# An edge sort on one core: the two payload numbers of an edge as 16-bit halves of one 32-bit word, and the product's columns shared 6 to 7

### What is the reference?

```python
# 6250 nodes, 206250 edges (sorted by dst), 64 edge types
h = relu(layernorm(x))
x = x + gat(h, src, dst)                       # edge softmax per target node, one pass over the edges
h = relu(layernorm(x))
for _ in range(3):                             # three hops over the edges, grouped by source
    left = agg[src] @ q_w
    right = tanh(edge_emb[edge_type] * agg[dst] @ k_w)
    att = sum(left * right, axis=1)            # softmax per source node follows, weighted sum, norm
    ...
```

### What was edited?

A payload word now holds both numbers as 16-bit halves, each with 2^14 added so that its pattern is that of a normal bf16 number. The product takes the word as one f32 number (a one-hot times a word gives the word or zero); TensorE then reads the product as twice as many bf16 columns, with the slot one-hot in bf16 too. ScalarE makes 6 of the 13 columns by one instruction each, where it made 3 by two each.

```diff
-SHARE = 3
+SHARE = 6
-VALID = 1 << 13
+VALID = 1 << 14
-        payload = arena[:, 5 * COLS:7 * COLS].rearrange("p (c j) -> p c j", j=2)
+        payload = column(5)
+        payload_halves = payload.bitcast(U16).rearrange("p (c j) -> p c j", j=2)
-        slot_hot = work[:, 2 * SC * NB:2 * SC * NB + 2 * SC * CAP].rearrange("p (a c n) -> p a c n", a=2, c=SC)
+        slot_hot = work[:, 2 * SC * NB:2 * SC * NB + SC * CAP].bitcast(BF16).rearrange("p (a c n) -> p a c n", a=2, c=SC)
-        carried = agg_flat[:, 0:4 * SC * NB].rearrange("p (a c j n) -> p a c j n", a=2, c=SC, j=2)
+        carried_flat = agg_flat[:, 0:2 * SC * NB]
+        carried = carried_flat.rearrange("p (a c n) -> p a c n", a=2, c=SC)
+        carried_halves = carried_flat.bitcast(BF16).rearrange("p (a c m) -> p a c m", a=2, c=SC)
...
# gather_runs, TensorE
-                    last = mm(bank[4 + h][0:CAP, 0:2 * NB], slot_hot[:, h, c, :], carried[:, h, c, :, :].rearrange("p j n -> p (j n)"), c == 0, c == SC - 1)
+                    last = mm(bank[4 + h][0:CAP, 0:2 * NB], slot_hot[:, h, c, :], carried_halves[:, h, c, :], c == 0, c == SC - 1)
# carry_share, ScalarE
-                    for j in range(2):
-                        last = nc.scalar.activation(carried[:, h, c, j, :], block_hot[:, h, c, :], ACT.Identity,
-                                                    scale=payload[:, n * SC + c, j:j + 1], bias=nought[:, 0:1])
+                    last = nc.scalar.activation(carried[:, h, c, :], block_hot[:, h, c, :], ACT.Identity,
+                                                scale=payload[:, n * SC + c:n * SC + c + 1], bias=nought[:, 0:1])
# copy_run and the copy of the sums, ScalarE
-                nc.scalar.copy(runs[:, n % 4, :].bitcast(U16).rearrange("p (s j) -> p j s", j=2),
+                nc.scalar.copy(runs[:, n % 4, :].bitcast(BF16).rearrange("p (s j) -> p j s", j=2),
-                nc.scalar.copy(summed[:, n % 2, :, :].rearrange("p j n -> p (j n)"), bank[4 + n % 2][0:CAP, 0:2 * NB]).then_inc(sum_copied, 1)
+                nc.scalar.copy(summed[:, n % 2, :, :], bank[4 + n % 2][0:CAP, 0:2 * NB].rearrange("p (n j) -> p j n", j=2)).then_inc(sum_copied, 1)
# carry, VectorE
-                V.tensor_tensor(carried[:, h, SHARE:, :, :],
-                                block_hot[:, h, SHARE:, :].rearrange("p c (o n) -> p c o n", o=1).to_broadcast([P, SC - SHARE, 2, NB]),
-                                payload[:, n * SC + SHARE:(n + 1) * SC, :].rearrange("p c (j o) -> p c j o", o=1).to_broadcast([P, SC - SHARE, 2, NB]), ALU.mult)
+                V.tensor_tensor(carried[:, h, SHARE:, :], block_hot[:, h, SHARE:, :],
+                                payload[:, n * SC + SHARE:(n + 1) * SC].rearrange("p (c o) -> p c o", o=1).to_broadcast([P, SC - SHARE, NB]), ALU.mult)
```

More of the change, by code:

```diff
@@ L76 @@
 KEEP, RESET, FORGET, TARGET = range(MW)
-assert SC % 2 == 1 and HALF % 2 == 1 and SC * P < MARK and 2 * SC * PAIRS == COLS and SORTED < 1 << 24 and P * COLS == WINDOWS * G and N < MASK and RELS <= 64 and E * 64 + NB < 1 << 24
+assert SC % 2 == 1 and HALF % 2 == 1 and SC * P < MARK and 2 * SC * PAIRS == COLS and SORTED < 1 << 24 and P * COLS == WINDOWS * G and N < MASK and MASK < VALID and RELS <= 64 and E * 64 + NB < 1 << 24
 ALU = mybir.AluOpType
@@ L724, in _ @@
                 both = other_f.bitcast(U16).rearrange("p (c j) -> p c j", j=2)
-                do(T.tensor_copy(both, payload))
+                do(T.tensor_copy(both, payload_halves))
                 scatter_all(1, lambda c: other_f.bitcast(I32)[:, c:c + 1], 16 * SC * PAIRS)
@@ L1250, in signal @@
                 dve.sem_inc(s, 1)
-            for a in (src_i, dst_i, type_i):
+            for a in (src_i, dst_i):
                 V.memset(a[96:P, LASTCOLS:COLS], PADKEY)
+            V.memset(type_i[96:P, LASTCOLS:COLS], 0)
             V.memset(shifted_i[96:P, LASTCOLS - 1:COLS], PADKEY)
@@ L1318, in fields @@
                 elif t == 5:
-                    do(V.tensor_copy(payload[:, :, 0], dst_i))
+                    do(V.tensor_scalar(payload_halves[:, :, 0], dst_i, float(VALID), None, ALU.add))
                 elif t == 7:
@@ L1326, in fields @@
                 elif t == 13:
-                    do(V.tensor_scalar(payload[:, :, 1], spare_i, float(VALID), None, ALU.add))
+                    do(V.tensor_scalar(payload_halves[:, :, 1], spare_i, float(VALID), None, ALU.add))
                 elif t == 14:
```

### Where does the old version spend its time?

One profiled execution on the slowest core, in us unless ns is written; L12 is line 12 of the kernel. 1 busy time (PEld: TensorE's weight loads), 2 busy tenths in 40 slices (PEclk: granted clock), 3 DMA queues, 4 the chain that ended last, 5 costly groups with the idle time before them and its releaser, 6 DMA issues.

```text
span 9490.3 us, 272737 instructions
## 1 busy us (share of the span) xinstructions
PE 7929.3 (84%) x61105; PEld 6877.1 (72%) x61105; DVE 7755.3 (82%) x33672; ACT 7493.0 (79%) x24462; POOL 6751.5 (71%) x6982
## 2 busy tenths in 40 slices
PE   7967777777776888888888888888887888888887
PEld 6856666666665777777776777777776777777776
DVE  8989999999997777777777777777777777777777
ACT  6749999999987777777777777777777777777777
POOL 2447777777775777777776777777776777777775
PEclk9989999999998999999999999999999999999999
DMA  2014444444444555555555555555556555555555
GB/s 69 5 43 108 109 108 108 109 108 108 108 111 138 162 155 162 155 162 155 162 155 175 158 158 159 158 159 159 158 159 173 159 160 156 161 156 161 156 161 149
DMA packets 1143525, 1312.29 MB, mean 138 GB/s; under 512 B 446820, under 2 KB 858554, under 8 KB 1143132
## 3 DMA queue, kind: packets, MB, share of 16 engines
q1 hardware_dynamic: 915270, 852.41, 29.2%
q0 software_dynamic: 226448, 455.12, 19.6%
q10 hardware_dynamic: 1670, 3.16, 0.1%
HBM read 1041.61 MB, written 264.66 MB: 138 GB/s over the span
## 4 chain that ended last, share of the span: by engine, by line
POOL 30%; PE 22%; issue 17%; DMA 16%; DVE 10%; ACT 3%; SPq 1%; POOLq 1%; DVEq 0%; ACTq 0%
POOL arena L753 26%; PE bank L795 17%; DMA arena<-agg_d,arena 12%; POOL agg L753 4%; DMA agg<-feat_d,arena 2%; PE bank L925 2%; DVE agg L1707 2%; DVE agg L1697 2%; ACT arena L1113 1%; PE bank L972 1%; PE bank L957 1%; DVE arena L1806 1%; DMA edges_by_source<-agg,run_at 1%; DVE arena L1687 1%; SPq L544 1%
## 5 line engine op out<-in xcount | busy, mean ns | idle before, releaser
L753 POOL DMA_INDIRECT arena<-agg_d,arena x5124 | 4884.1, 953 | 1720.8 <-issue 1458.1
L1806 DVE TENSOR_TENSOR arena<-arena,bank 128x256 f32<-128x256 f32 x2562 | 1079.1, 421 | 1380.0 <-DMA arena<-agg_d,arena 1159.0
L795 PE MATMUL bank<-arena,agg 128*128 128x129 f32 x10248 | 1753.4, 294 | 304.4 <-ACT agg L1193 297.4
L753 POOL DMA_INDIRECT agg<-feat_d,arena x1708 | 1617.0, 947 | 541.4 <-issue 399.4
L795 PEld LDWEIGHTS bank<-arena,agg 128*128 128x128 f32 x10248 | 1371.7, 195 | 426.9 <-issue 403.1
L1189 ACT ACTIVATE arena<-arena 128x1 f32<-128x1 f32 x2562 | 755.1, 295 | 1161.2 <-DVE arena L1671 1106.1
L795 PE MATMUL bank<-tmp,wide 128*128 128x256 f32 x5124 | 1569.3, 389 | 19.9 <-DMA wide<-left_d 19.9
L795 PE MATMUL bank<-tmp,kw_s 128*128 128x256 f32 x5124 | 1561.6, 387 | 0.7 <-ACT tmp L1201 0.7
L972 PE MATMUL bank<-ident,arena 128*128 128x128 f32 x5124 | 1025.4, 282 | 505.2 <-DVE arena L1806 501.2
L972 PEld LDWEIGHTS bank<-ident,arena 128*128 128x128 f32 x5124 | 691.5, 143 | 931.8 <-DVE arena L1806 713.8
L1184 ACT ACTIVATE arena<-agg,arena 128x256 f32<-128x256 f32 x2562 | 1342.2, 524 | 15.9 <-DVE arena L1799 10.3
(11 more groups left out here) (255 smaller groups left out, 16491.8 us busy)
## 6 DMA issues: line engine op xcount, KB each, us to landing
state_d<-arena SPq DMA_DIRECT2D x488, 455.0 KB
arena<-key_d SPq DMA_DIRECT2D x489, 448.0 KB
arena<-type_d SPq DMA_DIRECT2D x367, 448.0 KB
wide<-left_d SPq DMA_DIRECT2D x2562, 64.0 KB
arena<-agg_d,arena POOLq DMA_INDIRECT x5124
agg<-feat_d,arena POOLq DMA_INDIRECT x1708
arena<-er_d SPq DMA_DIRECT2D x854, 1.0 KB
wide<-state_d SPq DMA_DIRECT2D x188, 65.0 KB
```

What stands on the lines that cost most here:

```text
L753: nc.gpsimd.indirect_dma_start(out=rows[:, k % n, c, :], out_offset=None, in_=table, in_offset=bass.IndirectOffsetOnAxis(ap=peer_r[:, k, c ...
L795: return nc.tensor.matmul(out, lhsT, rhs, start=start, stop=stop)
L1806: V.tensor_tensor(val_r[:, j % R, :, 0:F], hop_rows[:, j % U, :, :], bank[0][:, 0:G].rearrange("p (c f) -> p c f", c=2), ALU.mult).then_in ...
```

### How long did it take before?

| | us |
|---|---|
| time, median of 3 (lowest to highest) | 9495.89 (9485.14 to 9503.01) |
| the profiled execution, its span | 9492.12, 9490.3 |
| busy over the span: PE, DVE, ACT, POOL | 7929.3, 7755.3, 7493.0, 6751.5 |
| first and last part of the sort: first L1535, landing of the last store | 59.46, 619.19 |

### Did it help?

New time over old: 0.9943, so faster.

The changed kernel took 9449.42 us (median of 5, 9428.46 to 9451.41) against 9503.01 us before (median of 5): 53.6 us less, ratio 0.9943, 95% interval 0.9931 to 0.9955. The forecast was 55 us less, 9441 us. The two profiled executions have spans of 9490.3 and 9426.6 us.

What follows compares the result with a forecast made beforehand. TensorE was taken as the sort's bound at 4.07 us a chunk, VectorE and, with signs, ScalarE nearly as full. Savings of 49 and 6 us, together 55, gave 9496 - 55 = 9441 us, with 9425 to 9474 for 8 in 10.

Steps and rivals of the forecast that it cites:

- 49 us from the 75 chunks of the sort without signs: Sort chunks without signs: they become VectorE's and lose about 0.65 us each, 49 us together.
- 6 us from the 49 in which ScalarE also makes signs: Sort chunks with signs: they stay at ScalarE's 4.05 us, except about 12 that take 4.62 us: 6 us there.
- TensorE would stop being the bound: Sort: the gather's 2.39 us becomes 0.6 to 0.9 us, so TensorE needs about 2.4 us a chunk.
- VectorE would set 3.35 us a chunk: Sort: the product falls from 980 to 343 elements, about 0.7 us less, so VectorE's 4.03 becomes 3.35 us.
- nothing would change for ScalarE: Sort: ScalarE still makes six activations of 49 columns, so sign chunks stay at its 4.05 us.
- the way to the other side: Sort: idle TensorE's clock falls, 2.4 us a chunk become 4.8, 124 chunks give 9583 us; slower overall had 0.04.
- GpSimd's chain of stores would fit under 3.35 us: Sort: each store waits for the one before, 2.22 + 0.95 = 3.17 us undisturbed, under VectorE's 3.35 us.

### Why the prediction came out right in sum and wrong in two terms

The main cause of the 53.6 us is VectorE's shorter product: 343 elements in 0.50 us instead of 980 in 1.16 us in each of 124 chunks. With the shorter bf16 sums kept and 588 elements of product given back to VectorE, the kernel took 9500.4 us against 9498.76 before (ratio 1.0001), and the stretch from the first to the last product 545.4 us against 546.6 before and 485.9 with the change. With VectorE's short product kept and 34 idle matmuls a chunk added to TensorE, the kernel took 9454.83 us (ratio 0.9958) and the stretch 501.2 us; with TensorE's whole time put back it would be some 515 to 520 us (an estimate). So VectorE's cut alone is worth about half of the gain or more, and needs TensorE's for the rest. The forecast was 55 us less: 49 us from the 75 chunks of the sort without signs, 6 us from the 49 in which ScalarE also makes signs.

- That TensorE would stop being the bound held. Its sum went from 2.39 us (26 f32 passes) to 0.75 us (13 bf16 matmuls), inside the 0.6 to 0.9 us that were forecast. But it was worth nothing alone, since VectorE stood right behind it (4.03 against 4.07 us a chunk). It had to go too: with 1.64 us of idle matmuls a chunk added to TensorE, plain chunks took 3.90 us instead of 3.35.
- That VectorE would set 3.35 us a chunk where ScalarE has no signs held: 3.35 us in the late chunks.
- That nothing would change for ScalarE, so that the 49 chunks with signs would stay at its 4.05 us for a gain of 6 us, was wrong: plain ones fell to 3.83 us, and that part of the sort gained 21.5 us. Twelve of these chunks, which have other work on VectorE, gave 7.9 us of it (4.62 to 3.96 us each; from 4.62 to the forecast's 4.05 would be 6.8 us, not 6). The others gave 13.5 us where nothing had been forecast. The trace before gives 4.07 us for the round, and ScalarE's busy share in it, 97.25 of 100 us, would be 3.96 us. But about 0.25 us of each round was ScalarE following TensorE's sum and turn, which the records show as two late starts and hardly as idle time. ScalarE is the bound of the plain sign chunks, only at 3.83 us: with 3 of its 6 activations taken away they took 3.51 us.
- That the other 75 chunks would lose 0.65 us each, 49 us, was too much: those parts gained 7.7 + 31.5 = 39.2 us. The clock took most of the rest, which the prediction had named as the way to the other side, at 4.8 us for every chunk. It fell in some chunks only, most of them behind a long one. From 372 to 376 us, after 3.97 us without a matmul, 0.50 was granted, which is the 1.2 GHz level, and 0.95 in the next 4 us. The chunk behind that gap took 4.20 instead of 3.35 us. Of the two levels the Trainium skill, TensorE: Matmul & The Clock Gate, section "What's actually happening", says that the slower is the default and activity releases the faster; this case's trace agrees, with rank matmuls of 1.43 us behind the gap and 0.82 us a chunk later. In the two parts VectorE waited 10.1 us for slow rank matmuls, and 1.9 us with filler matmuls put into 14 of the gaps (9436.73 us, ratio 0.9935, not to be told apart from the change's 0.9943). With the filler eight such chunks came back to 3.35 us, which is 6.7 us, 5.0 of them in these parts. The five chunks from product 60 on, which still went at ScalarE's pace (3.82 to 4.00 us), gained about 1 us together instead of 3.
- That GpSimd's chain of stores would fit under 3.35 us held in most chunks: VectorE waited for a landing 5 times, 2.1 us in all.

So +15 us in the sign chunks and -10 us in the others nearly cancelled, and that the sum came so close to the forecast is partly luck. The trace's 60.7 us in the sort and the 53.6 us between the medians differ by 7 us; single executions of the changed kernel lie 23 us apart, and the profiled one is the fastest of them.

### What carries over to other kernels?

Where several engines are nearly full in one loop, a cut on the busiest is worth only the distance to the next, so work out every engine's round before pricing any cut, and take the round from starts in the trace: a high busy share may hide short waits behind a neighbour. When a cut moves the bound away from TensorE, look for the longest stretches without a matmul that it leaves: a stage that ran at full clock because TensorE was the bound may then run at half clock behind some of them. Slow matmuls cost time only where no other engine's work covers them: with VectorE's work put back, ranks were slow in 53 of 124 chunks and VectorE waited for none of them; in the changed kernel they were slow in 24 and cost it 11.9 us.

### What did the runs show of the hardware that was not expected?

One f32 matmul of 98 columns costs nearly four times a bf16 one here: two passes of 92 ns (2.39 us for 26 passes) against 48 ns (1.64 us for 34 added bf16 matmuls). Over the kernel's own short sums the ratio is 3.2 (2.39 against 0.75 us for 13 columns).

A store took GpSimd 0.95 us where VectorE was idle and 1.8 us on average before, and the longer time goes with VectorE's product: in the chunk at 200 us of the kernel before, the store begins 0.33 us into the product and ends with the reduce that follows it:

```profile
200.93 1.65 POOL L622 DMA_INDIRECT edges_by_source<-agg,run_at  x1 [2.36 <-ACT agg L1052]
201.69 0.89 DVE L1561 TENSOR_REDUCE slot<-bank 128x7 f32<-128x343 f32 x2
```

With the shorter product the median store fell from 1.79 to 1.19 us. With 490 elements of product a chunk it was 1.46 us, with 343 and 588 in two products 2.01 us; other runs with 343 gave 1.13 and 1.32 us. The changed kernel:

```profile
L625 POOL DMA_INDIRECT edges_by_source<-agg,run_at x124: 947/1186/3833, 72.0 to 555.8; - x124
```

The columns are shortest, median and longest in ns, then first and last start. The Trainium skill, SBUF — State Buffer, section "Who interferes with whom", states that a VectorE instruction with two SBUF inputs contends with a GpSimd instruction that reads SBUF; the medians would fit that, though no run here took the product's second input away to test it.
